# Log series of the decay gates on GpSimd, routing earlier on VectorE, second half of V's low halves on GpSimd, and another order of projections and experts in each head

### Which function is being tuned?

```python
x = hidden_states                       # (8, 512, 256), one row of 512 tokens to a core
xn = layernorm(x)
# power attention: 8 key heads, each with 2 query heads, head width 128
log_g = log_sigmoid(6.906768 + xn @ Wg)             # one decay gate a token and key head
G = cumsum(log_g)
a = where(causal, ((q @ k.T) * scale) ** 2 * exp(G_t - G_s), 0)
y = (a @ v) / (a.sum(-1) + 1e-6);  s = y @ Wc + bc
# experts: 32 routed (best 4 of 8 groups, then best 6) and 2 shared
h_e = square(relu(xn @ W1_e.T)) @ W2_e.T
x = x + s * silu(sum_e gate_e * h_e)
# second layer: gated linear mixer with a short convolution, 16 routed and 4 shared experts
x = x + mixer(layernorm(x)) * silu(experts(layernorm(x)))
```

### What was edited?

The log series moves to GpSimd. The routing chain, which was spread over the first head, begins in the opening on VectorE. ScalarE makes a second copy of V's second half into `x` and `mixed`, and GpSimd subtracts from it. `x` is loaded later, 12 warm-up matmuls are dropped, and the token loads become two. In each head the order of projections, norm, weighing and filler changes, and so does the number of filler slots. The cut diff:

```diff
-FILLED = ("  x x", " xxxx", "xxxxx", "xxxxx", "xxxxx", "xxxxx", "xxxx ", "xxx  ")
+FILLED = (" xx x", "xxxxx", "xxxxx", "xxx x", "xxx x", "xxx x", "xxx x", "xxx  ")
-WARM_UP, WARM_TURN, WARM_NORM = 10, 6, 14
+WARM_UP, WARM_NORM = 10, 14
...
@@ sync
-            for t in range(TT):
-                sp.dma_start(x_tok[:, t], a["x_tok"][t * P:(t + 1) * P]).then_inc(tok_loaded[t], 16)
+            for n in range(HALVES):
+                tiles = slice(n * TT // 2, (n + 1) * TT // 2)
+                sp.dma_start(x_tok[:, tiles], a["x_tok"].rearrange("(t p) d -> p t d", p=P)[:, tiles]).then_inc(tok_loaded[n], 16)
             load_w(0)
+            load_w(1)
             sp.dma_start(rw0[:, :, :], a["rw0"]).then_inc(rw0_loaded, 16)
-            load_w(1)
...
-            sp.dma_start(x[:, :, :], a["x"]).then_inc(x_loaded, 16)
...
+                if h == 1:
+                    sp.wait_ge(v_ready1, TT)
+                    sp.dma_start(x[:, :, :], a["x"]).then_inc(x_loaded, 16)
...
@@ tensor
-                    if t % 2:
-                        keep_warm(WARM_TURN)
...
             values(0, [3])
+            values(1, [0])
             decay_sums()
-            values(1, [0])
+            values(1, [1])
             turn_g()
-            values(1, [1])
...
                 fill(f[1])
+                if h == 0:
+                    pe.wait_ge(qk_ready, REP + 1)
+                    turn_gates(0, weight0, proj_ps)
                 scores(h, 4)
                 norm(h, 0)
                 weigh(h, 0)
                 scores(h, 5)
                 if h:
                     output(h - 1, 0)
-                fill(f[2])
+                fill_z(f[2])
                 if h:
                     output(h - 1, 1)
+                fill_out(f[2])
                 if not last:
                     project(h + 1, 0)
                 fill(f[3])
+                norm(h, 1)
+                weigh(h, 1)
                 if not last:
                     project(h + 1, 1)
-                if h == 0:
-                    pe.wait_ge(qk_ready, 3 + 2)
-                    turn_gates(0, weight0, proj_ps)
+                fill(f[4])
                 if not last:
                     project(h + 1, 2)
-                norm(h, 1)
-                weigh(h, 1)
-                fill(f[4])
...
@@ scalar
                 act.activation(v_hi[:, t, part * VHALF:(part + 1) * VHALF], v_bank(part, t), ACT.Copy).then_inc(v_hi_ready, 1)
+                if part:
+                    act.activation(v_copy(t), v_bank(part, t), ACT.Copy).then_inc(v_copied, 1)
...
@@ vector
             v_low(0, [1])
+            route0_scores()
             qk_low(0, 0)
-            log_gates()
+            route0_groups()
             qk_low(0, 1)
             v_low(0, [2])
+            route0_pick()
             qk_low(0, 2)
+            v_low(0, [3])
             sum_gates()
-            v_low(0, [3])
+            route0_experts()
             copy_g()
-            v_low(1, [0])
-            v_low(1, [1])
...
@@ gpsimd
+            def log_gates():
+                link = Chain(pool, log_steps)
+                pool.wait_ge(absz_ready, 1)
+                link(pool.tensor_scalar(z[:, :], z[:, :], 0.0, None, ALU.min))
+                pool.wait_ge(ratio_ready, 1)
+                link(pool.tensor_tensor(q2[:, :], ratio[:, :], ratio[:, :], ALU.mult))
+                link(pool.tensor_scalar(poly[:, :], q2[:, :], -2.0 / 17.0, -2.0 / 15.0, ALU.mult, ALU.add))
+                for odd in (13, 11, 9, 7, 5, 3, 1):
+                    link(pool.tensor_tensor(poly[:, :], poly[:, :], q2[:, :], ALU.mult))
+                    link(pool.tensor_scalar(poly[:, :], poly[:, :], -2.0 / odd, None, ALU.add))
+                link(pool.tensor_tensor(poly[:, :], poly[:, :], ratio[:, :], ALU.mult))
+                pool.tensor_tensor(logg, poly[:, :], z[:, :], ALU.add).then_inc(logg_ready, 1)
...
             split_lo(0, VHALF // P)
             split_lo(1, VHALF // P)
-            for p in range(2, 6):
+            split_lo(2)
+            log_gates()
+            for p in range(3, 6):
                 split_lo(p)
```

More of the change, by code:

```diff
@@ L136, in used_by, with reach @@
     return len(OPENING) + sum(len(there) for there in STEPS[:step + 1])
+def reach(step):
+    return len(OPENING) + 2 + step if step < 1 else used_by(step) + AHEAD_W
 def ahead(step):
-    begun = {0: 1, 1: 1}.get(step, 0)
-    first = used_by(step - 1) + AHEAD_W
-    return range(len(OPENING) + 1 + step, len(OPENING) + 2 + step) if begun else range(first, used_by(step) + AHEAD_W)
+    return range(reach(step - 1), reach(step))
 class Chain:
@@ L244, in program @@
         z, absz, den, ratio, poly, logg = dec
-        u, q2 = (one_ps[:, 1, n * small:(n + 1) * small] for n in range(2))
-        g = area(AT_INV + 6 * small, P)
+        u, q2 = (scratch[:, AT_INV + n * small:AT_INV + (n + 1) * small] for n in (6, 7))
+        g = area(AT_INV + 8 * small, P)
         x_tok, norm_tok = area(LN_XC, TT, D), area(LN_SQ, TT, D)
@@ L282, in v_bank, with v_copy @@
             return (acc_ps if part else ring_ps)[:, t % 2]
+        def v_copy(t):
+            return (mixed if t // KC else x)[:, t % KC]
         def turned(n):
@@ L299, in program @@
             "const_filled const_ready cols_loaded rw0_loaded rw1_loaded")
-        tok_loaded = [sem(f"tok_loaded{n}") for n in range(TT)]
+        tok_loaded = [sem(f"tok_loaded{n}") for n in range(HALVES)]
         x_loaded, tok_stats, tok_var, tok_ln, tok_dev, tok_newton, tok_normed, tok_turned = sems(
@@ L307, in program @@
             "mean_ready centred squared_ln var_ready ln_var rstd_raw newton normed xn_hi_ready xn_ready log_ready log_out")
-        absz_ready, u_ready, logg_ready, sums_ready, g_filled, g_ready, g_turned, g_spread, g_t_ready, g_stored, dec_steps = sems(
-            "absz_ready dec_u_ready logg_ready sums_ready g_filled g_ready g_turned g_spread g_t_ready g_stored dec_steps")
+        absz_ready, u_ready, ratio_ready, log_steps, logg_ready, sums_ready, g_filled, g_ready, g_turned, g_spread, g_t_ready, g_stored, dec_steps = sems(
+            "absz_ready dec_u_ready ratio_ready log_steps logg_ready sums_ready g_filled g_ready g_turned g_spread g_t_ready g_stored dec_steps")
         rt_logit, rt_score_ready, rt_gates, rt_turned, rt_copied, rt_stored0, rt_stored1, rt_steps, rt_scaled, rt_ln, rt_root = sems(
             "rt_logit rt_score_ready rt_gates rt_turned rt_copied rt_stored0 rt_stored1 rt_steps rt_scaled rt_ln rt_root")
-        v_proj, v_hi_ready, v_ready = sems("v_proj v_hi_ready v_ready")
+        v_proj, v_hi_ready, v_ready, v_copied, v_ready1 = sems("v_proj v_hi_ready v_ready v_copied v_ready1")
         g_loaded = sem("g_loaded")
@@ L444, in _ @@
                 load_ahead(step + 1)
+                if h == 0:
+                    store_gates(ex0, E0, 1)
+                    load_gates(ex0, 0)
                 load_next_gates(ex0, f[2])
@@ L449, in _ @@
                 load_ahead(step + 3)
+                if h == 1:
+                    sp.wait_ge(v_ready1, TT)
+                    sp.dma_start(x[:, :, :], a["x"]).then_inc(x_loaded, 16)
                 load_next_gates(ex0, f[3])
                 load_ahead(step + 4)
-                if h == 0:
-                    store_gates(ex0, E0, 1)
-                    load_gates(ex0, 0)
                 load_next_gates(ex0, f[4])
@@ L525, in values @@
                     bank = v_bank(part, t)
-                    after(pe, v_ready, n - 1 if t >= 2 else 0)
                     if part == 1:
                         pe.wait_ge(log_out, 1)
+                    after(pe, v_copied if part else v_ready, t - 1)
                     for k in range(KC):
@@ L547, in project @@
                     after(pe, out_added, KC * (h - 1))
-                if h == 1 and turn == 2:
+                if h == 1 and turn == 0:
                     pe.wait_ge(rt_copied, 1)
@@ L594, in weigh @@
                 if q == 0 and h == HKV // 2:
-                    pe.wait_ge(v_ready, 2 * TT)
+                    pe.wait_ge(v_ready1, TT)
                 after(pe, y_ready, i)
@@ L647, in out_first @@
                 if e == 0:
-                    pe.wait_ge(v_ready, 2 * TT)
+                    pe.wait_ge(v_copied, TT)
                 pe.wait_ge(ex0.h_split, e + 1)
@@ L657, in out_first, with fill_z, fill_out, fill @@
                     mm.then_inc(ex0.used, 1)
-            def fill(e):
+            def fill_z(e):
                 if e is not None:
                     z_first(e)
-                    if e:
-                        out_first(e - 1)
+            def fill_out(e):
+                if e:
+                    out_first(e - 1)
+            def fill(e):
+                fill_z(e)
+                fill_out(e)
             def z_second(e):
@@ L968, in _ @@
             v_high(1, [0])
+            v_high(1, [1])
             decays(0)
-            v_high(1, [1])
             for h in range(HKV):
@@ L974, in _ @@
                     y_high(h - 1, 1)
```

(60 more changed lines are left out.)

### What did one profiled run look like?

The page is one execution under the profiler, slowest core; times in us unless marked ns, Lnnn a source line. Parts: engine busy times, 40 slices in busy tenths (PEclk is TensorE's granted clock), DMA queues, the critical chain, the costliest instruction groups (busy, mean ns, idle before and its releaser), DMA issues.

```text
span 430.5 us, 5145 instructions; the slowest of 8 cores (425.0 to 430.5 us)
## 1 busy us (share of the span) xinstructions
PE 376.0 (87%) x1735; PEld 305.2 (71%) x1735; DVE 275.5 (64%) x484; ACT 238.2 (55%) x433; POOL 139.5 (32%) x138
## 2 busy tenths in 40 slices
PE   6994929788997997998898899889779999999994
PEld 5983717677775885886776777667659777888883
DVE  4468754665865766767576586677546986744534
ACT  3455543574765657576577476465366744444532
POOL 3432141133225215225223321411201335565441
PEclk9999757899999999999999999999999999999998
DMA  5414121505423323531440462321200236656401
GB/s 142 95 55 135 37 73 57 120 4 159 118 77 92 117 99 76 160 119 44 126 128 9 160 122 73 87 67 56 67 7 2 73 83 211 173 186 156 137 2 49
DMA packets 17530, 40.38 MB, mean 94 GB/s; under 512 B 2560, under 2 KB 3296, under 8 KB 17504
## 3 DMA queue, kind: packets, MB, share of 16 engines
q1 hardware_dynamic: 17504, 40.05, 33.1%
HBM read 39.40 MB, written 0.64 MB: 93 GB/s over the span
## 4 chain that ended last, share of the span: by engine, by line
PE 70%; DVE 15%; ACT 6%; DMA 4%; issue 3%; SPq 1%; POOL 0%; DVEq 0%
PE ring_ps L119 14%; PE ring_ps L121 13%; PE ring_ps L120 12%; PE acc_ps L119 6%; PE acc_ps L121 5%; PE acc_ps L120 5%; PE one_ps L586 3%; PE one_ps L585 2%; PE one_ps L119 2%; PE one_ps L120 2%; PE one_ps L121 2%; DMA scratch<-gates 2%; DVE ring_ps L1258 1%; DVE qk_lo L1248 1%; DMA scratch<-in_x_tok 1%
## 5 line engine op out<-in xcount | busy, mean ns | idle before, releaser
L1517 POOL TENSOR_TENSOR w_lo<-w_raw,w_hi 128x512 fp32r<-128x512 f32 (+2 forms) x65 | 91.8, 1421 | 168.6 <-ACT w_hi L808 168.6
L119 PE MATMUL ring_ps<-xn_hi,w_hi 128*128 128x512 f32 (+1 forms) x208 | 83.8, 403 | 22.2 <-DVE qk_lo L1248 16.4
L120 PE MATMUL ring_ps<-xn_lo,w_hi 128*128 128x512 f32 (+1 forms) x208 | 81.8, 393 | 0.0
L121 PE MATMUL ring_ps<-xn_hi,w_lo 128*128 128x512 f32 (+1 forms) x208 | 81.7, 393 | 0.0
L119 PEld LDWEIGHTS ring_ps<-xn_hi,w_hi 128*128 128x128 f32 x208 | 39.9, 192 | 35.0 <-DVE qk_lo L1248 19.4
L875 ACT ACTIVATE a_hi<-ring_ps 128x512 fp32r<-128x512 f32 (+2 forms) x48 | 25.2, 525 | 49.8 <-DVE ring_ps L1258 49.7
L808 ACT ACTIVATE w_hi<-w_raw 128x768 fp32r<-128x768 f32 (+1 forms) x69 | 48.9, 709 | 4.1 <-DMA w_raw<-in_w_e 3.5
L121 PEld LDWEIGHTS ring_ps<-xn_hi,w_lo 128*128 128x128 f32 x208 | 39.9, 192 | 8.6
L120 PEld LDWEIGHTS ring_ps<-xn_lo,w_hi 128*128 128x128 f32 x208 | 40.0, 192 | 6.6
L1309 DVE TENSOR_TENSOR h_lo<-scratch,h_hi 128x512 fp32r<-128x512 f32 x34 | 36.8, 1082 | 10.1 <-ACT scratch L901 10.1
L1248 DVE TENSOR_TENSOR qk_lo<-ring_ps,qk_hi 128x512 fp32r<-128x512 f32 x24 | 16.6, 690 | 28.0 <-ACT qk_hi L870 27.6
(11 more groups left out here) (231 smaller groups left out, 856.6 us busy)
## 6 DMA issues: line engine op xcount, KB each, us to landing
scratch<-gates SPq DMA_DIRECT2D x24, 512.0 KB, 5.1
w_raw<-in_w_e SPq DMA_DIRECT2D x34, 256.0 KB, 2.8
w_raw<-in_w_e SPq DMA_DIRECT2D x20, 384.0 KB, 3.5
w_raw<-in_w_qk SPq DMA_DIRECT2D x8, 384.0 KB, 4.2
wc_raw<-in_w_c SPq DMA_DIRECT2D x8, 256.0 KB, 4.2
scratch<-g_rows SPq DMA_DIRECT2D x7, 256.0 KB, 4.2
w_raw<-in_w_v SPq DMA_DIRECT2D x4, 256.0 KB, 4.3
w_raw<-in_w_mix SPq DMA_DIRECT2D x3, 256.0 KB, 2.7
```

The lines of the kernel that those rows point to most:

```text
L119: pe.matmul(out, w_hi, x_hi, start=first, stop=False)
L120: pe.matmul(out, w_hi, x_lo, start=False, stop=False)
L121: return pe.matmul(out, w_lo, x_hi, start=False, stop=last)
L1517: ins = pool.tensor_tensor(w_lo[:, p % W_SLOTS, there], w_raw[:, p % RAW_SLOTS, there], w_hi[:, p % W_SLOTS, there].bitcast(F32), ALU.subt ...
```

### How long did it take before?

| stretch of the profile (us) | TensorE busy | VectorE busy | ScalarE busy | GpSimd busy | granted clock |
|---|---|---|---|---|---|
| 15 to 30 (15.0) | 15.00 | 9.73 | 8.00 | 5.66 | 1.00 |
| 30 to 45 (15.0) | 8.86 | 11.80 | 8.06 | 4.28 | 0.89 |
| 45 to 55 (10.0) | 7.89 | 8.21 | 6.57 | 1.69 | 0.82 |
| 55 to 65 (10.0) | 2.93 | 5.00 | 3.32 | 3.46 | 0.52 |
| 65 to 75 (10.0) | 9.36 | 4.18 | 3.69 | 1.86 | 0.79 |
| 75 to 85 (10.0) | 7.72 | 6.37 | 5.93 | 1.29 | 0.83 |
| 150 to 200 (50.0) | 45.39 | 34.52 | 32.51 | 15.61 | 1.00 |
| whole span (430.5) | 376.0 | 275.5 | 238.2 | 139.5 | 0.969 |

### Faster or slower?

Change in run time: -2.8%.

| | before | after |
|---|---|---|
| median of 4 runs (us) | 431.08 (430.64 to 431.78) | 418.56 (418.33 to 420.06) |
| slowest core's span in the profile (us) | 430.5 | 418.0 |
| that core's TensorE clock | 0.969 | 0.969 |
| start of head 0 / 1 / 2 / 7 on that core (us) | 31.20 / 74.89 / 110.13 / 281.51 | 33.68 / 68.11 / 102.60 / 267.06 |
| first-layer experts begun before head 1 / 2 / 7 | 2 / 6 / 30 | 3 / 8 / 29 |

The change makes the kernel faster: the ratio of the times is 0.9716, 95% interval [0.9689, 0.9742], which is 12.5 us.

What follows compares the result with a forecast made beforehand. TensorE was taken to bound the kernel, busy for 376 of 430.5 us, so its idle time and clock count. Sum: 431 - 13 - 8 - 4 - 2 + 3 + 4 = 411 us, range 402 to 421.

Steps and rivals of the forecast that it cites:

- Waits that were to go in the later heads: 13 us off: Later heads: separating adjoining users of the projection bank removes TensorE's idle time, 13 us off over six to seven heads.
- New waits: 4 us on: New waits of the reordered heads, together with ScalarE's four extra copies, add 4 us.
- 8 us for the wait: First head: with routing begun in the opening, the projection's 7.9 us wait and shorter ones go, 8 us off.
- 4 us for the clock: First head: closing the gap gives back part of the low granted clock of 0.52 to 0.83, 4 us off.
- The waits behind the low halves of the scores: First head: the 8.4 us behind the low half of the scores is left mostly alone.
- The opening: 3 us on: Opening: V's low halves stand behind GpSimd's 18 linked operations of over 5 us, so TensorE waits some 3 us.
- The log series of over 1 us a link: Strongest way to a slower kernel: gates 15 us later, low clock 8 us more, heads' gain eaten, 434 us; slower 0.04.
- The tail: 2 us off: Tail: a second expert covers the 2.33 us wait for y, 2 us off.

### Why the time came out inside the range, and which of the prediction's terms did not hold

**The main cause.** The kernel gained 12.5 us (431.08 to 418.56 us), as 12.0 us in the first head and 3.5 us in the next, less 2.5 us in the opening and 1.3 us in the five heads after them, where the new order gave back what it took. In the first head two holds stood side by side on the projection bank: VectorE reached the projection's low half only at the end of the routing, at 60.1 us, and ScalarE reached the high half only at 57.3 us, behind decays, weight halves and squares. In the kernel before:

```profile
57.26 0.58 ACT L870 ACTIVATE qk_hi<-ring_ps 128x512 fp32r<-128x512 f32 x1
...
60.09 0.68 DVE L1248 TENSOR_TENSOR qk_lo<-ring_ps,qk_hi 128x512 fp32r<-128x512 f32 x1
...
60.83 0.79 PE L119 MATMUL ring_ps<-xn_hi,w_hi 128*128 128x512 f32 x1 [7.94 <-DVE qk_lo L1248]
```

The change takes the first hold away and puts norm and weighing, 3 us of matrix products, over the second, so that the wait of 7.94 us became 2.53 us. Each part alone does little for the time: early routing with the old order of the heads took 430.2 us, and the new order with the routing put back took 431.3 us. That second kernel also met collisions of VectorE with GpSimd worth some 3.8 us and turned the gates at another place, so it is no clean price of the routing. By the median over the cores the first head took 43.4 us before, 39.4 us with early routing and the old order, and 33.5 us with the whole change, with one expert of 2.73 us more in it. With early routing and the old order, moving the high and the low half of that one projection ahead of the queues gave 426.1 us; on the kernel before, the high half alone moved ahead gave 431.4 us, no change.

The forecast was 411 us, so the time fell into the range with 7.6 us of error, most of it in the later heads: the forecast took 9 us net off them, and heads 1 to 6 gave 2.2 us (3.5 us in head 1, less 1.3 us in the others). That the range held is owed to its width and to the first head, and not to a right account of the later ones.

**Waits that were to go in the later heads: 13 us off.** They went: from 110 to 300 us the waits for the projection's low half (1.41 us a head) and for the second addition (0.87 us a head) are not in the profile after. In head 1 a wait of 2.28 us behind the scores' low half went as well, which the forecast had not counted.

**New waits: 4 us on.** This is the step that failed: the term was far too small. Once only the filler's first product (1.4 us) stood between the two output products, the wait for the first product's addition grew from 0.73 to 2.09 us a head, and one of 1.07 us for h's low half came new. Over heads 2 to 6 that is 12.2 us (5 x 2.43), where 11.4 us went (5 x 2.28), and two falls of the clock, at 1.6 us each, came on top. That would be 4 us lost, where the starts of the heads show 1.3 us. A head with five experts and no fall took 34.84 us before and 34.43 us after, although its waits had grown by 0.15 us; where these 0.56 us a head come from is open. The forecast had read the cover that TensorE's order gives, and not the place of the addition in VectorE's order, behind the division and a low half that waits for ScalarE. With the addition alone moved ahead on VectorE the kernel took 408.7 us; with the second output product alone put back behind both filler products it took 411.4 us. Both held a clock of 1.00 from 75 to 290 us. The placing of the addition thus costs 9.9 us and the split of the filler 7.1 us; they are two cures of one wait, so they don't add up.

The starts of the heads on the slowest cores, at 2.73 us an expert, give the account. Twelve matrix products with starts 0.227 us apart make an expert.

| stretch | before (us, experts) | after (us, experts) | gain on equal work |
|---|---|---|---|
| to head 0 | 31.20 | 33.68 | -2.5 |
| head 0 | 43.69, 2 | 34.43, 3 | 12.0 |
| head 1 | 35.24, 4 | 34.49, 5 | 3.5 |
| heads 2 to 6 | 171.38, 24 | 164.46, 21 | -1.3 |
| head 7 and tail, to the second layernorm | 39.36, 4 | 42.26, 5 | -0.2 |
| from there to the end | 109.6 | 108.7 | 0.9 |

Heads 2 to 6, which the forecast counted on for most of its 13 us, lost 1.3 us. Head 1 gained 3.5 us.

**First head: 8 us for the wait and 4 us for the clock.** The size was right, 12.0 us, and so was its split: TensorE's waits in this head fell from 16.0 to 7.8 us, which leaves 3.8 us for the clock. But two errors met there. The long wait was put down to routing alone, and the queue of ScalarE behind it was not seen: that wait gave 5.4 us and not 7.9, and with early routing and the old order it was still 6.20 us. The waits behind the low halves of the scores, which the forecast left mostly alone, gave 3.7 us in this head (6.1 to 2.5 us). The waits around the turning of the gates gave 0.7 us, and 1.6 us came new ahead of the norm. That the sum came out is luck. Which of routing's and V's low halves leaving VectorE shortened them was not separated. The Trainium skill, page "TensorE: Matmul & The Clock Gate", section "Wait — 56ns, not 53.3ns?", puts the start-to-start time of back-to-back products of 512 columns at 426.7 ns at the lower level and 215.7 ns at the upper. This case's timelines show 0.43 us and 0.23 us, the first as stated, the second a little slower.

**The opening: 3 us on.** Head 0 began at a median of 31.3 us over the cores where it was 29.5 us, 1.8 us later, and 2.5 us on the slowest core. The kernels of the experiments with the same opening had medians of 29.8 to 31.5 us, so the cost is known to about 1 us. A linked step on GpSimd came to 0.36 us from start to start, so the chain took 6.3 us, and TensorE waited 1.6 us for the low halves behind it. The log series of over 1 us a link, from which a slower kernel was worked out, did not come. Its 434 us are 411, 15 and 8 added up, and leave out the heads' gain of 13 us that was to be lost too.

**The tail: 2 us off.** The 2.33 us wait for y is gone, and the third fall of the clock and the longer wait of head 7 took the gain back.

Not tried: the log series back on VectorE, V's low halves back on VectorE, and the dropped warm-up products, so their shares stay open.

### What carries over to other kernels?

A wait for a bank ends when the last of its readers has run, and a reader runs when its own engine's order comes to it. So when filler is put between two users of a bank, follow each reader back in its engine's order and see what stands in front of it. Two holds on one bank hide each other: only the later one shows in the profile, and taking it away pays no more than the gap to the next. Here that gap was 1.7 us (7.94 to 6.20). Tests that took away one hold, then the other, then both, found it.

### What did the hardware show that was not expected?

Operations of VectorE with both operands in SBUF were stretched while GpSimd worked. In the changed kernel h's low half took 1.59 us beside GpSimd's subtraction and 0.68 us without it:

```profile
192.11 1.30 POOL L1518 TENSOR_TENSOR w_lo<-w_raw,w_hi 128x512 fp32r<-128x512 f32 x1
...
192.37 1.59 DVE L1319 TENSOR_TENSOR h_lo<-scratch,h_hi 128x512 fp32r<-128x512 f32 x1 [0.79 <-ACT scratch L919]
...
205.16 0.68 DVE L1319 TENSOR_TENSOR h_lo<-scratch,h_hi 128x512 fp32r<-128x512 f32 x1
```

With the routing put back into the first head, small operations of 0.23 to 0.29 us took 1.17 to 1.25 us each while GpSimd made V's low halves, some 3.8 us over four of them. So work moved to GpSimd is not free for VectorE. Operations of VectorE that read one operand from PSUM kept their 0.69 us. The Trainium skill, page "SBUF — State Buffer", section "SBUF: two separate sides", states that the two engines share one pair of ports as an exclusive lock for a whole instruction when VectorE has two SBUF inputs or runs in a 2-port mode. The traces agree: h's low half has two SBUF inputs, began 0.26 us behind the start of GpSimd's operation and ended 0.55 us behind its end. Low halves of h that met only the last 0.3 us of such an operation took 0.85 us and ended 0.55 us behind it too. One of the small operations that were stretched (L1216, 1.17 us) has a single SBUF input; the profile doesn't tell its mode.

The same wait of about 2.1 us on TensorE was followed by the lower clock in three of the seven heads and not in the other four. No wait of 1.41 us or less in heads 2 to 6, before or after, was. With early routing and the old order, a clock fall came behind a wait of 2.33 us in the tail; the kernel before had the same wait and kept 1.00 there on the core shown. The fall in one head, in the timeline of the changed kernel:

```profile
121.46 0.47 PE L119 MATMUL ring_ps<-y_hi,wc_hi 128*128 128x512 f32 x1 [2.09 <-issue]
...
122.46 0.40 PE L120 MATMUL ring_ps<-y_lo,wc_hi 128*128 128x512 f32 x1
...
123.06 0.63 PE L119 MATMUL acc_ps<-h_hi,w_hi 128*128 128x512 f32 x1
```
